# Adding o' to xT on GpSimd in two halves per tile, with the variance and the folded units of the product later

## What was changed

GpSimd now does the addition of o' to the tile of `xT`, one tile behind the loop, in two halves of 16 chunks, between its own `km` and `vm`; VectorE keeps the last tile's. The squares wait for each half. In VectorE's order the variance of tile a-2 goes from ahead of the second expansion and division to behind `prep`, and `prep` goes behind `finish_o`. TensorE's sums of squares go from step 0 to step 3 of a tile and ScalarE's logarithm from step 2 to step 4. The order of jobs asks for two steps more before a folded unit.

```diff
@@ -86,7 +86,7 @@
     for j in range(total):
         s0, s1 = j * NCH / per, (j + 1) * NCH / per
         raw = [t for t in left[h] if s1 <= 8 * (t + 1) + 1 and h < SUMMED]
-        has = [t for t in left[h] if s0 >= 8 * (t + 1) + 6]
+        has = [t for t in left[h] if s0 >= 8 * (t + 1) + 8]
         t = max(raw) if raw else min(has)
         left[h].remove(t)
         order.append((h, t, not raw))
@@ -440,6 +440,15 @@
                         "p (g f s j) -> p f s g j", g=4, f=2, s=4)[:, hf]
                     s_vm.inc(g.tensor_copy(dst, src))
 
+                def fold(a):
+                    g.wait_ge(s_ot.h, a + 1)
+                    g.wait_ge(s_g.h, RAWEND[a] + 1)
+                    for half in range(2):
+                        part = xT[:, a, 16 * half:16 * half + 16, :]
+                        s_fold.inc(g.tensor_tensor(part, part,
+                                                   oT(a).unsqueeze(1).to_broadcast([128, 16, 128]),
+                                                   ALU.add))
+
                 vm(0)
                 vm(1)
                 for a in range(T):
@@ -448,6 +457,9 @@
                             load_w(h)
                     if a + 1 < T:
                         km(a + 1)
+                    if a >= 1:
+                        fold(a - 1)
+                    if a + 1 < T:
                         vm(2 * a + 2)
                         vm(2 * a + 3)
 
@@ -562,7 +574,7 @@
                         if k >= 2:
                             evicted(te, k - 2)
                         if o:
-                            te.wait_ge(s_fold.h, t + 1)
+                            te.wait_ge(s_fold.h, 2 * t + 2)
                         if kind == "ar" and t == 0:
                             te.wait_ge(s_ar.h, 32)
                     if k == 0 and c % 8 == 0:
@@ -664,10 +676,12 @@
                         te.wait_ge(s_ve.h, 4)
                     elif H % 2 == 0:
                         te.wait_ge(s_ot.h, H // 2)
-                    elif H >= 3:
-                        te.wait_ge(s_vs.h, H // 2)
+                        if H >= 4:
+                            te.wait_ge(s_vs.h, H // 2 - 1)
                     else:
-                        te.wait_ge(s_dv.h, 1)
+                        te.wait_ge(s_dv.h, H)
+                        if H == 2 * T - 1:
+                            te.wait_ge(s_vs.h, T - 1)
                     s_tr.inc(te.transpose(pM[:, 0:128], m[f"e{H % 2}"], idf))
 
                 def mean_o(a):
@@ -678,7 +692,7 @@
 
                 def var_x(a, after):
                     te.wait_ge(s_sq.h, a + 1)
-                    te.wait_ge(s_dv.h, after)
+                    te.wait_ge(s_ot.h, after)
                     te.matmul(pM, m["oneb"], m["sr0"], start=True, stop=False)
                     s_vr.inc(te.matmul(pM, m["oneb"], m["sr1"], start=False, stop=True))
 
@@ -710,8 +724,8 @@
                                 mean_o(a - 1)
                             if i == 5:
                                 turn_e(2 * a)
-                            if i == 0 and a >= 2:
-                                var_x(a - 2, 2 * a - 1)
+                            if i == 3 and a >= 2:
+                                var_x(a - 2, a)
                 assert k == NB and c == 0
                 reduce_p(NSTEP - 1)
 
@@ -720,14 +734,14 @@
                     for c in range(NCH):
                         mm(k, c)
                         if k == NB and c == 8:
-                            var_x(T - 2, 2 * T - 1)
+                            te.wait_ge(s_dv.h, 2 * T - 1)
+                            var_x(T - 2, T - 1)
                         if k == NB and c == 28:
                             turn_e(2 * T - 1)
                         if k == NB + 1 and c == 16:
                             mean_o(T - 1)
                         if k == NB + 5 and c == 24:
-                            te.wait_ge(s_ot.h, T)
-                            var_x(T - 1, 2 * T)
+                            var_x(T - 1, T)
                         if k == FIRST[12] - 1 and c == 16:
                             turn_h(0)
                         if kind == "d" and t + 1 < T and c == 16:
@@ -864,7 +878,7 @@
                     while k < NB and done_step(k) == n:
                         evict_z(k)
                         k += 1
-                    if i == 2 and a >= 2:
+                    if i == 4 and a >= 2:
                         deviation(a - 2)
                 assert k == NB
 
@@ -1074,15 +1088,17 @@
                 def fold(a):
                     v.wait_ge(s_ot.h, a + 1)
                     v.wait_ge(s_g.h, RAWEND[a] + 1)
-                    s_fold.inc(v.tensor_tensor(xT[:, a, :, :], xT[:, a, :, :],
-                                               oT(a).unsqueeze(1).to_broadcast([128, NCH, 128]),
-                                               ALU.add))
+                    for half in range(2):
+                        part = xT[:, a, 16 * half:16 * half + 16, :]
+                        s_fold.inc(v.tensor_tensor(part, part,
+                                                   oT(a).unsqueeze(1).to_broadcast([128, 16, 128]),
+                                                   ALU.add))
 
                 def squares(a):
-                    v.wait_ge(s_fold.h, a + 1)
                     if a >= 1:
                         v.wait_ge(s_vs.h, a)
                     for half in range(2):
+                        v.wait_ge(s_fold.h, 2 * a + half + 1)
                         src = xT[:, a, 16 * half:16 * half + 16, :]
                         sq = m["sq"].rearrange("p (c n) -> p c n", c=16)
                         own()
@@ -1117,17 +1133,13 @@
                 for a in range(T):
                     if a >= 1:
                         extract(2 * a - 1)
+                        expand(a, 1)
+                        div(2 * a - 1)
+                        finish_o(a - 1)
+                    if a + 1 < T:
+                        prep(a + 1)
                     if a >= 2:
                         variance(a - 2)
-                    if a >= 1:
-                        expand(a, 1)
-                    if a >= 1:
-                        div(2 * a - 1)
-                    if a + 1 < T:
-                        prep(a + 1)
-                    if a >= 1:
-                        finish_o(a - 1)
-                        fold(a - 1)
                     extract(2 * a)
                     if a + 1 < T:
                         expand(a + 1, 0)
```

## The computation

```python
# x: (2, 8192, 4096); 32 heads of 128, laid out (d h)
q = x @ Wq + bq                      # (rows, 128, 32)
k = x @ Wk + bk;  v = x @ Wv + bv    # (rows, 128)
p = softmax(q_h * k / sqrt(128))     # per row and head, over 128 entries
o = sum(p * v)                       # (rows, 128)
x = layernorm(x + broadcast(o, 32 heads))
# feed-forward: base product and 8 routed low-rank experts
y = x @ base_W.T + base_b + lora(x)  # 4096 x 4096 base_W, rank 16, router of 15
x = layernorm(x + y)
```

## Baseline

| what | value |
|---|---|
| time, median of 3 | 1283.71 us |
| profiled execution: its own time, its span | 1279.41 us, 1277.9 us |
| TensorE (PE) busy over the span | 1194.7 us, 93% |
| VectorE (DVE) busy | 809.9 us, 63% |
| GpSimd (POOL) busy | 218.7 us, 17% |
| 600 to 700 us: PE, DVE, POOL busy | 98.33, 75.32, 8.68 us |
| 700 to 800 us: PE, DVE, POOL busy | 95.14, 83.17, 7.53 us |
| all waits of PE, 545 to 945 us | 9.5 us, 8 times, longest 1.7, for DVE at L1048 |
| DVE, mean of one: fold L1077, o' L1072 | 2293 ns, 281 ns |
| DVE, mean of one: extraction L1044, L1048 (x3) | 350 ns, 350 ns |
| DVE, mean of one: variance L1107, L1113; prep L995, L996 | 685, 154; 351, 346 ns |

### Profiler output for the unedited kernel

The page is one execution under the profiler, slowest core; times in us unless marked ns, Lnnn a source line. Parts: engine busy times, 40 slices in busy tenths (PEclk is TensorE's granted clock), DMA queues, the critical chain, the costliest instruction groups (busy, mean ns, idle before and its releaser), DMA issues.

```text
span 1277.9 us, 27291 instructions; the slowest of 8 cores (1257.9 to 1277.9 us)
## 1 busy us (share of the span) xinstructions
PE 1194.7 (93%) x10236; PEld 902.5 (71%) x10236; DVE 809.9 (63%) x1239; ACT 444.3 (35%) x721; POOL 218.7 (17%) x326
## 2 busy tenths in 40 slices
PE   2899899999999968999999999999999999998996
PEld 1688778888888857866666666666689976554553
DVE  0800037939393963667777888887655534997994
ACT  0011011111111000077777767777721100554556
POOL 4000101111111120010010010100000012664652
PEclk9899999999999988999999999999999999999998
DMA  9999899998989897000040030400463044667668
GB/s 140 170 169 168 130 168 167 148 170 138 171 142 175 148 168 131 2 28 16 14 80 14 14 80 14 80 14 14 81 118 78 14 83 119 234 222 225 240 224 283
DMA packets 80865, 153.13 MB, mean 120 GB/s; under 512 B 13536, under 2 KB 40416, under 8 KB 78560
## 3 DMA queue, kind: packets, MB, share of 16 engines
q0 software_dynamic: 26160, 89.26, 42.9%
q1 hardware_dynamic: 54576, 62.12, 15.9%
HBM read 193.41 MB, written 47.19 MB: 188 GB/s over the span
## 4 chain that ended last, share of the span: by engine, by line
PE 46%; DMA 29%; DVE 12%; issue 8%; ACT 3%; POOL 1%; SPq 0%; DVEq 0%; ACTq 0%; POOLq 0%
PE pF L581 26%; DMA wqs<-wq 14%; DMA y<-yo 6%; PE pS L624 5%; DMA w<-wt 4%; DVE wqk L966 4%; DMA z<-za 3%; DVE wr L950 3%; PE pF L752 3%; PE pN L655 3%; PE pS L639 3%; PE pF L576 2%; ACT yo L919 2%; DVE sq L1089 1%; PE pM L773 1%
## 5 line engine op out<-in xcount | busy, mean ns | idle before, releaser
L581 PE MATMUL pF<-w,xT 128*128 128x256 bf16 x6656 | 781.7, 275 | 35.6 <-DMA w<-wt 14.9
L581 PEld LDWEIGHTS pF<-w,xT 128*128 128x128 bf16 x6656 | 641.7, 99 | 155.8 <-issue 75.7
L847 ACT ACTIVATE p<-pS 128x1024 bf16<-128x1024 f32 x256 | 248.2, 1021 | 170.6 <-PE pS L639 170.2
L966 DVE TENSOR_REDUCE wqk<-wqs 128x64 bf16<-128x2048 bf16 x64 | 145.0, 2280 | 187.4 <-DMA wqs<-wq 187.4
L827 ACT ACTIVATE za<-pF 128x256 bf16<-128x256 f32 x112 | 42.9, 383 | 368.3 <-PE pF L581 351.7
L950 DVE TENSOR_REDUCE wr<-w 128x64 bf16<-128x2048 bf16 x44 | 160.2, 3656 | 1.5 <-DVE w L941 0.8
L752 PE MATMUL pF<-w,xT 128*128 128x512 bf16 x512 | 125.8, 379 | 3.2 <-DMA w<-wt 3.2
L474 POOL TENSOR_TENSOR row<-tm,row 128x512 bf16<-128x512 f32 x96 | 110.7, 1155 | 98.4 <-DVE tm L1251 75.6
L919 ACT ACTIVATE yo<-row,nm,rs 128x512 f32<-128x512 bf16 x96 | 73.9, 808 | 73.2 <-DMA y<-yo 71.3
L752 PEld LDWEIGHTS pF<-w,xT 128*128 128x128 bf16 x512 | 49.8, 98 | 59.1 <-issue 4.6
L55 POOL DMA_DIRECT2D wqs<-wq x64 | 34.0, 532 | 269.2 <-DVE wqk L966 269.2
(11 more groups left out here) (124 smaller groups left out, 857.9 us busy)
## 6 DMA issues: line engine op xcount, KB each, us to landing
w<-wt POOLq DMA_DIRECT2D x64, 512.0 KB, 15.0
wqs<-wq POOLq DMA_DIRECT2D x64, 512.0 KB, 11.0
y<-yo SPq DMA_DIRECT2D x96, 256.0 KB, 3.0
xT<-xt POOLq DMA_DIRECT2D x15, 1024.0 KB, 86.3
y<-y SPq DMA_DIRECT2D x32, 256.0 KB, 3.0
z<-za SPq DMA_DIRECT2D x112, 64.0 KB, 9.8
row<-z SPq DMA_DIRECT2D x16, 448.0 KB, 5.1
z<-zo SPq DMA_DIRECT2D x96, 64.0 KB, 1.5
```

What stands on the lines that cost most here:

```text
L581: ins = te.matmul(out[:, 0:HW], xT[:, t, c, :], W[SLOT[h]][:, c, :], start=(c == 0), stop=(kind == "z" and c == NCH - 1))
L847: s_ex.inc(sc.activation(PB[n % 2][:, x * 1024:x * 1024 + 1024], pS[x], AF.Exp, scale=SCALE_Q))
L966: s_wqr.inc(v.reduce_sum(wqk[:, c, 64 * half:64 * half + 64], src, axis=AX.X))
```

## Timing with the edit

Change in run time: +7.1%.

The changed kernel takes 1375.33 us against 1283.49 us in the same comparison: 7.1% slower, ratio 1.071, 95% interval 1.0688 to 1.0733. The prediction was 1355 us, range 1290 to 1380.

What follows compares the result with a forecast made beforehand. TensorE was taken to set the pace, with under 10 us to gain. A chain of 13.7 us against 8.85 stalls it about 5 us in each of 15 tiles, 73 us, giving 1355 us, range 1290 to 1380.

Steps and rivals of the forecast that it cites:

- No gain to be had: In the loop TensorE waits only 9.5 us, so freeing VectorE gives under 10 us; 2.3 us per fold ends as idle time.
- Exclusion in the other direction: GpSimd's add halves would hold VectorE's prep operations with two SBUF inputs, so prep waits out both halves, 9.2 us.
- The delay of the extraction: From TensorE's mean to extraction's end 13.7 us against 8.85, so TensorE stalls about 5 us in 15 tiles, 73 us.
- each half of the add: GpSimd's add of 2048 columns, claimed at about 4.6 us from 1.155 us for 512 columns.
- the part of prep behind the hold: The last two prep operations on VectorE, after GpSimd's second half, claimed at 0.7 us.
- Folded jobs no risk: The folded units do not suffer: the order of jobs comes out unchanged, with steps to spare; no time charged.
- The strongest rival: GpSimd's reads hold VectorE not or only in pieces, all hides under TensorE: about 1282 us; within 2% had chance 0.22.

## Review

### Why the prediction was right, and which term it lacked

The main cause of the loss is that GpSimd's add and some of VectorE's operations exclude each other. The change put `prep` (VectorE's work on q and k ahead of the next tile's scores) behind o', exactly where GpSimd starts its two adds of 4.05 us. Two prep operations, t1q (0.29 us before) and nm (0.35 us), then took 3.85 and 3.98 us and ended with the two adds. The extraction came that much later, and TensorE waited 76.0 us for it in the loop where it had waited 9.5; after those waits its matmuls ran partly at the lower clock, which cost 25.6 us more.

- **No gain to be had: right.** The prediction held that TensorE sets the pace and that the 2.3 us taken off VectorE per tile would end as idle time. With the adds on GpSimd and prep moved ahead of o', out of their way, the kernel still took 1305.06 us, ratio 1.0152 to the kernel before, and VectorE stood idle for 38.4 us ahead of the variance, for which it had not waited before. In that kernel GpSimd still held expand, the mask product behind the extraction, so it doesn't show what the adds alone would be worth; no kernel with the adds on GpSimd was faster than the one before.
- **Exclusion in the other direction: right.** It was inferred from a single small GpSimd operation that took 1.35 us instead of 0.45 beside a VectorE operation with two SBUF inputs. Adds on GpSimd whose sum nobody reads brought the kernel to the same time as the change: with all real adds back on VectorE, they took it from 1301.52 to 1374.73 us. The Trainium skill says so in "SBUF — State Buffer", "Who interferes with whom": a VectorE instruction with two SBUF inputs contends with a GpSimd instruction that reads SBUF, and whichever comes first has the shared port pair for its whole length. The trace agrees: with prep ahead of o', expand, with two inputs in SBUF, took 3.63 us instead of 1.22 beside the add, while the variance, with one operand in PSUM, stayed at 0.69.
- **The delay of the extraction: right in size, partly by luck.** From TensorE's mean through o', the adds, prep and variance to the end of the extraction 13.7 us were predicted. In one tile it ran from 661.77 to 675.62 us, 13.85 us, and TensorE waited 5.2 us where about 5 were forecast. Single terms were off and cancelled: each half of the add took 4.05 us, not 4.6, and the part of prep behind the hold 1.6 us (671.31 to 672.87), not 0.7. The forecast counted 15 such tiles and 73 us. The timeline shows 14 long waits of 4.5 to 5.6 us, 72.9 us together, since the last tile has no prep; the other waits came to 3.1 us where the kernel before had 9.5, so the waits grew by 66.5 us.
- **The step that was missing: TensorE's clock.** The prediction counted waiting only. After a 5.2 us wait the granted clock stood at 0.51 for the next 4.3 us, and over the loop the same matmuls took 399.52 us instead of 373.92, 25.6 us more. That term, less the 6.5 us by which the waits fell short of the forecast, is why 1375 was measured and not 1355; the stated range held it without naming it. A kernel with VectorE delayed by reductions that nobody uses, and no GpSimd adds, lost 29.8 us in the same way, so it comes with the waits and does not need GpSimd.
- **The order was not free.** The prediction had prep and the variance in its chain, but gave the new order no price of its own. With the adds on VectorE and the new order kept, the kernel took 1301.52 us, ratio 1.0128: with prep and the variance ahead of it, the extraction ended 9.2 us after the mean, and TensorE, whose transpose came 8.85 us after the mean in the kernel before, waited 0.54 us for it. The prices do not simply add, since either the adds back on VectorE or prep back ahead of o' leaves 1.3 to 1.5% of the 7.1%.
- **Folded jobs no risk: right.** The jobs that need a tile with o' were forecast not to wait for the later add. The order of jobs that the two kernels compute is the same, so asking for two steps more changed nothing; and in the changed kernel's loop every wait of TensorE that the trace shows ended with VectorE's extraction, none with an add.

The strongest rival, that GpSimd would not hold VectorE and the time would end at about 1282 us, is ruled out by t1q and nm alone.

### What to carry to other kernels

Before work moves from VectorE to GpSimd, list what VectorE does in the time the GpSimd instruction runs, and what of it stays within SBUF. Here operations with two SBUF inputs, and one with a single input and its result there, waited until the GpSimd instruction ended, while those that read PSUM ran on. They matter if a bottleneck engine waits behind them. Here 8.1 us of adds were hidden in GpSimd's idle time and still cost about 5 us per tile, and moving the colliding prep ahead of the adds took back most of it. Price a wait of TensorE by its length and by the matmuls that follow it at the lower clock: here 66.5 and 25.6 us.

### What the runs showed that was not expected

- The first operation held was t1q, a TENSOR_SCALAR with a single tensor input and one scalar per partition: 3.85 us instead of 0.29, source and result both in SBUF. The same kind of operation reading PSUM, in the extraction, stayed at 0.35 us under the add. The Trainium skill, "VectorE: DVE Perf Modes", "Mode 2×_2P — use both read ports for one tensor", says that a single-source operation within SBUF can use both ports; the trace agrees with that, in so far as of these two only the one within SBUF was held. Not every such operation is: a TENSOR_SCALAR of a single column within SBUF (ep, 128x1) kept its 0.15 us under an add.
- Reductions of one input ran on unchanged: with adds on GpSimd that nobody reads, two of them ran mostly beside such an add and took 0.27 us each, as against 0.28 before. GpSimd itself lost nothing visible to VectorE's operations in the changed kernel: its halves took 4.048 to 4.063 us.
- Shorter waits cost clock too. With prep ahead of o', eight waits of up to 3.4 us came to 18.8 us, 9.3 more than before, and the loop's matmuls took 385.78 us, 11.9 more, at a clock of 0.96: the clock cost more than the added waiting. In the kernel before (eight waits, up to 1.7 us) and with the adds on VectorE in the new order (21 waits, up to 2.1 us) the loop's mean clock read 1.00. Even so it fell in the second of these: after a wait of 2.10 us the granted clock stood at 0.50 from 697 to 699 us, while after another of 2.09 us, which ended at 800.47 us, it stayed at 1.00. So the length of a wait does not by itself say whether the clock falls.

```profile
695.40 0.40 PE L665 MATMUL pN<-p,vm 128*32 128x512 bf16 x4 [2.10 <-DVE e L1060]
```

```profile
697.00:699.00 2.00, 2.00 (x14) 0.66 (x11) 0.22 (x1) 0.17 (x1) 0.00 (x0) 0.50 0.00 0
```
